# The products with a tile of zeros that open the FFN's PSUM banks are left out

### What does this kernel compute?

```python
# x [8, 128, 256], ctx [8, 128, 128]
x = x + xattn(layernorm(x), ctx, Wq, Wk, Wv, Wo, gq, gk)     # 16 heads of 128
h = layernorm(x).reshape(1024, 256)
Wg, Wu, Wd = dequant_nvfp4(gate...), dequant_nvfp4(up...), dequant_nvfp4(down...)
gate = h @ Wg.T          # [1024, 2048]
up   = h @ Wu.T          # [1024, 2048]
inter = gelu(gate) * up
x = x + inter @ Wd.T     # down: [1024, 2048] x [2048, 256]
```

### What was edited?

The tile of zeros, its memset and the four products with it are gone. The very first down product of each bank (that of its even token tile) carries the start flag; the odd token tile's first product doesn't, as its columns lie in the same bank that was opened before it.

```diff
-        zeros = sb("zeros", [P, P], F16)
...
-            nc.gpsimd.memset(zeros[:, :], 0.0).then_inc(pool_self, 1)
-            pool.wait_ge(pool_self, 5)
+            pool.wait_ge(pool_self, 4)
...
-                if first:
-                    for n in range(2):
-                        nc.tensor.matmul(bank[SUM[2 * half + n]][:, :], zeros[:, :], wq_hi[:, 0, 0:512],
-                                         start=True, stop=False)
                 w = slice(c * 1536 + 768 * i + 512, c * 1536 + 768 * i + 768)
                 for t in range(4):
                     a = slice(P * t, P * t + P)
                     ins = three(sum_tile(half, t), (pt_ring[:, u % 2, 0, a], pt_ring[:, u % 2, 1, a]),
-                                (wf_hi[:, w], wf_lo[:, w]), False, last and t % 2 == 1)
+                                (wf_hi[:, w], wf_lo[:, w]), first and t % 2 == 0, last and t % 2 == 1)
```

### Where does the old version spend its time?

One profiled execution on the slowest core, in us unless ns is written; L12 is line 12 of the kernel. 1 busy time (PEld: TensorE's weight loads), 2 busy tenths in 40 slices (PEclk: granted clock), 3 DMA queues, 4 the chain that ended last, 5 costly groups with the idle time before them and its releaser, 6 DMA issues.

```text
span 332.1 us, 8225 instructions
## 1 busy us (share of the span) xinstructions
PE 313.9 (95%) x2972; PEld 227.6 (69%) x2972; DVE 258.5 (78%) x542; ACT 226.0 (68%) x557; POOL 218.3 (66%) x204
## 2 busy tenths in 40 slices
PE   0789999999999999999999999999999999999995
PEld 0478788878787878786878866655555566655554
DVE  2999999999989998999989877773578458733343
ACT  3889999899999999999999984242433244233221
POOL 1498999778779899797897994784055708540000
PEclk9999999999999999999999999999999999999999
DMA  7991068371745272425141400000000000000011
GB/s 204 379 336 49 2 75 179 89 156 34 160 96 118 66 156 46 102 47 100 35 112 34 65 2 0 3 1 0 2 0 2 0 0 2 0 2 1 0 65 63
DMA packets 39544, 23.07 MB, mean 69 GB/s; under 512 B 31441, under 2 KB 35665, under 8 KB 39377
## 3 DMA queue, kind: packets, MB, share of 16 engines
q1 hardware_dynamic: 38944, 22.29, 28.2%
q10 hardware_dynamic: 560, 0.26, 0.3%
HBM read 14.16 MB, written 1.05 MB: 46 GB/s over the span
## 4 chain that ended last, share of the span: by engine, by line
PE 56%; DVE 18%; POOL 12%; issue 7%; DMA 4%; SPq 1%; ACT 1%; DVEq 0%; ACTq 0%; POOLq 0%
PE bank L1218 17%; PE bank L1220 17%; PE bank L1219 17%; POOL roots L460 8%; DVE q_ring L895 3%; DVE bank L873 3%; DVE pt_ring L888 3%; DVE squares L903 3%; PE bank L1242 2%; DMA stage<-wv_t 2%; DMA gains<-gk 2%; PE bank L1266 2%; SPq L340 1%; POOL xn L472 1%; POOL q_sq_lo L445 1%
## 5 line engine op out<-in xcount | busy, mean ns | idle before, releaser
L606 ACT ACTIVATE prob<-bank,neg_top,roots 128x128 f32<-128x128 f32 x128 | 57.2, 472 | 0.0
L489 POOL TENSOR_TENSOR ffn<-stage,sc_hi 128x512 f16<-128x512 f16 (+1 forms) x30 | 32.5, 1103 | 37.3 <-DVE stage L966 37.3
L658 ACT ACTIVATE prob<-bank 128x512 f32<-128x512 f32 x32 | 19.1, 596 | 52.9 <-PE bank L1220 52.9
L460 POOL TENSOR_TENSOR roots<-squares,mhalf 128x8 f32<-128x8 f32 x23 | 43.6, 1895 | 16.4 <-DVE squares L918 14.8
L988 DVE SCALAR_TENSOR_TENSOR bank<-bank,prob 128x512 f32<-128x512 f32 x32 | 22.3, 698 | 35.3 <-ACT prob L658 35.2
L1218 PE MATMUL bank<-xt_hi,ffn 128*128 128x512 f16 x128 | 48.5, 379 | 0.0
L1219 PE MATMUL bank<-xt_lo,ffn 128*128 128x512 f16 x128 | 48.5, 379 | 0.0
L1220 PE MATMUL bank<-xt_hi,ffn 128*128 128x512 f16 x128 | 48.5, 379 | 0.0
L1218 PE MATMUL bank<-xt_hi,wq_hi 128*128 128x128 f16 x256 | 44.5, 219 | 0.9 <-DVE xt_lo L833 0.5
L1220 PE MATMUL bank<-xt_hi,wq_lo 128*128 128x128 f16 x256 | 44.5, 219 | 0.0
L1219 PE MATMUL bank<-xt_lo,wq_hi 128*128 128x128 f16 x256 | 44.5, 219 | 0.0
(11 more groups left out here) (116 smaller groups left out, 967.8 us busy)
## 6 DMA issues: line engine op xcount, KB each, us to landing
stage<-packed SPq DMA_DIRECT2D x8, 384.0 KB, 3.9
stage<-scales SPq DMA_DIRECT2D x64, 48.0 KB, 2.3
stage<-wq SPq DMA_DIRECT2D x4, 512.0 KB, 7.7
stage<-wo SPq DMA_DIRECT2D x2, 1024.0 KB, 11.3
stage<-wk SPq DMA_DIRECT2D x4, 256.0 KB, 6.1
stage<-wv_t SPq DMA_DIRECT2D x1, 1024.0 KB, 7.5
out<-x_sb SPq DMA_DIRECT2D x8, 128.0 KB, 1.8
x_sb<-x SPq DMA_DIRECT2D x1, 768.0 KB, 10.4
```

The costliest lines, as they stand in the source:

```text
L460: nc.gpsimd.tensor_tensor(roots[:, n % 4, :, :].rearrange("p w h -> p (w h)"), squares[:, n % 4, :, :].rearrange("p w h -> p (w h)"), mhal ...
L489: ins = nc.gpsimd.tensor_tensor(dst[:, :, k], mags[:, :, k], sc[:, k].unsqueeze(1).broadcast_to([P, 2, b - a]), ALU.mult)
L606: ins = nc.scalar.activation(prob[:, t % 2, h], S_BANK[t % 2][:, h], ACT.Exp, scale=query_part(roots, t)[:, i:i + 1], bias=neg_top[:, t % ...
L658: nc.scalar.activation(prob[:, u % 2, :], bank[GATE[u % 2]][:, :], ACT.Gelu_apprx_tanh, scale=1.0 / (S_F * S_X)).then_inc(gelued, 1)
```

### How fast was the old version?

| | |
|---|---|
| median of 3 runs | 334.3 us (333.5 to 334.56) |
| the profiled execution's own time | 333.87 us |
| its span in the profile | 332.1 us |
| TensorE busy (PE) | 313.9 us, 95% |
| VectorE busy (DVE) | 258.5 us, 78% |
| ScalarE busy (ACT) | 226.0 us, 68% |
| GpSimd busy (POOL) | 218.3 us, 66% |
| granted TensorE clock | 1.00 |

### Faster or slower?

The edit hardly moved the run time (-0.35%).

The kernel after takes 332.95 us (median of 22 runs, 332.33 to 334.43) against 334.26 us (22 runs, 333.5 to 335.24): ratio 0.9965, 95% interval 0.9955 to 0.9975. By this ratio it is 1.2 us less (334.26 x 0.0035), between 0.8 and 1.5 us; the medians themselves lie 1.31 us apart. The forecast was 333.8 us, 0.14% less, in a range from 333.0 to 334.7 us. The two profiled executions lie closer together than the medians, 333.49 us against 333.87 us, so the traces must be read in stretches.

The account below looks back on a forecast made before the run. The prediction took TensorE to set the pace in the FFN. From 334.3 us it took 0.43 us for the second pair and about 0.03 us for the first, giving 333.85 us; it predicted 333.8 us, range 333.0 to 334.7 us.

Parts of the forecast that it names:

- TensorE sets the pace in the FFN, and a pair of products is worth 0.43 us: FFN, 206 to 324.5 us: TensorE is busy throughout; dropping two pairs of products takes 0.86 us of its work away.
- The first pair's gain turns into a wait, the second's arrives: At 210 us nearly all of 0.43 us becomes waiting for GpSimd's rows; at 226.44 us the full 0.43 us reaches the end.
- The odd token tile's sum is opened by its even neighbour's flag, with the same instructions: FFN down products: the even tile's start flag opens the bank for the odd tile too, so nothing is added.
- The memset that goes at the start is off the path: Kernel start: removing it gains nothing, as TensorE's first product at 9.00 us is released by VectorE's split, not the constants.
- Within 0.3%: Whole kernel: the time changes by no more than 0.3% either way, chance 0.77; faster 0.15, slower 0.08.
- small shifts in the attention part: Attention part: shifted addresses and earlier constants change the order of waits, giving back about 1.5 us, for 335.4 us.

### Why was the prediction right about the FFN and missed half of the gain?

**Main cause.** The change brought 0.35% (interval 0.25% to 0.45%), 1.2 us. Two independent parts make it up. In the FFN, 0.44 us: from GpSimd's start on the last batch's rows to the last product it took 118.01 us before and 117.57 us after. And 0.61 us in the attention part, which has nothing to do with PSUM or the products: with the memset of zeros gone from the front of GpSimd's program, one of its roots (a power of -0.5 on 128x8 elements) near 153 us starts 0.14 us after its input in place of 0.44 us and takes 1.82 us in place of 2.13 us. Together 1.05 us, inside the interval of 0.8 to 1.5 us. Measured one by one, leaving out the products alone brought 0.17% (0.04% to 0.29%) and leaving out the tile with its memset alone 0.23% (0.09% to 0.37%).

**"TensorE sets the pace in the FFN, and a pair of products is worth 0.43 us": right.** With the products left out and the tile and its memset kept, the stretch took 117.57 us; with four products of the same size in their place it took 118.01 us, as before. The 0.44 us between them is one pair's worth, as only one of the two pairs arrives (next step). TensorE was the engine to look at: between 230 and 324.5 us it was busy for all of the 94.50 us, and VectorE, the next, for 53.27 us.

**"The first pair's gain turns into a wait, the second's arrives": right.** The forecast had TensorE arrive at the transpose of the last batch at 211.22 us and wait until about 211.6 us for GpSimd's input. It could have started it at 211.23 us, 0.11 us behind the last down product, and the transpose started at 211.66 us, as before at 211.65 us. The 0.03 us that the forecast still gave this pair did not come. With the transpose issued one tile later the wait was gone, the stretch fell by another 0.54 us to 117.03 us (0.43 us of it the wait, 0.12 us a shorter pair of transposes), and the kernel took 332.23 us against 333.88 us.

**"The odd token tile's sum is opened by its even neighbour's flag, with the same instructions": right as to the time.** The down products follow each other at 0.11 us before and after. The Trainium skill, in "PSUM — Partial Sum Buffer", section "The four PSUM rules", says that the start flag acts on the whole 2 KiB bank that holds the output, and that a later product without it overwrites what it finds unmarked and adds where a mark is. By that rule the zeros' products had no work to do; no row of a profile shows the marks themselves.

**"The memset that goes at the start is off the path": this step failed.** It was judged by the first thing that the memset could hold up, TensorE's first product, which hangs on VectorE's split (at 9.00 us before and 8.87 us after). That much is so. But in the kernel before one root far behind the memset in GpSimd's program paid 0.61 us for it, with VectorE waiting. The forecast put this at nothing. Neither addresses nor the earlier constants did it: with the tile allocated and no memset the root took 1.82 us; with no tile and a memset of one unread column behind the constants it took 2.13 us; with the same memset behind that root it took 1.82 us again. In each kernel of this case with one more memset ahead of the root it was the slow one (three traces), in each without it the fast one (five traces).

**The sum.** 334.3 - 0.46 us gave 333.8 us; with the missing term of 0.61 us it gives 333.2 us, against a measured 332.95 us, whose own interval is 0.3 us to either side. "Within 0.3%", held likeliest at 0.77, came out just on the other side. The range, from 333.0 us, holds the measured gain only just: 334.3 us x 0.9965 is 333.1 us, and the median of 332.95 us lies below it. No gain outside the FFN was counted on, so it is luck that 0.61 us more still ended at the edge of the range. The forecast had thought of small shifts in the attention part, but only as a way to get slower by about 1.5 us, for which it had no row, and by another mechanism, addresses and the time of the constants.

**Open.** Why the place of one instruction in the program costs 0.61 us was not found. The added instruction was a memset each time, and never more than one; whether another instruction, or two, would do the same was not tried. The late start stands alone among the 23 roots of this size in a trace; the 2.13 us less so, as the others take 1.63 to 2.10 us. One candidate is the fetch of GpSimd's own program; nothing measured here shows it. The Trainium skill, in "Runtime: NRT & Kernel Launch", section "Instruction fetch mechanics", says that an engine's sequencer gets its program in blocks, the next while it runs the current one, and calls the crossing of a block's edge mostly hidden. The traces mark the packets that carry instructions, and these do not tell the slow root from the fast one. None is under way while the root is late (152.46 to 152.90 us in the kernel before). The nearest ones start behind the root's start, at 153.48 and 153.88 us in the kernel before and at 153.45 and 153.90 us with the tile allocated and no memset, where the root is fast. Which engine they serve, and whether the root stood at an edge, is not known.

### What carries over to other kernels?

Read what follows the removed work on its own engine: here a pair of products was worth 0.43 us only where no wait for another engine stood behind it, and moving the waiter by one tile gave the loss back. An instruction that is off the path by its data may still be on it by its place: here one memset less at the front of a long, unrolled program changed the start and the duration of another instruction some 150 us further on. That this went the right way was luck, and nothing here says how to aim for it. So for a change of a few tenths of a per cent compare the starts of the same instructions in both traces over the whole span, not only in the stretch that was changed. When two profiled executions differ by less than the medians, look for an early difference, such as a transfer that started later, that hides a gain behind it.

### What did the runs show that was not expected?

- The same GpSimd instruction on 128x8 elements takes 1.82 or 2.13 us, and starts 0.14 or 0.44 us after its input, by whether one memset more stands ahead of it in GpSimd's program. It repeats to 0.01 us in eight traces, and none of the other 22 roots of this size in a trace starts more than 0.18 us after its input.
- A start that was 1.01 us later in the kernel after left only 0.62 us behind 62 us: about 0.4 us of it was taken up where TensorE had been idle for 0.25 us.
- A pair of 128x128 transposes holds TensorE for 0.34 us when its input has only just been written (0.05 us earlier) and for 0.22 us when its input has been there for 2 us.
